# Attention normalization moved from VectorE to GpSimd, with the raw value sum copied out by ScalarE and a coarser reciprocal transfer

## The edit

ScalarE copies the unnormalized value sum from `O` into a new SBUF tile `osum` at the end of the first quarter, and TensorE's next query projection waits for this copy. GpSimd multiplies `osum` with the reciprocal row, three times, into the tiles that VectorE and ScalarE wrote before: the rounded high part, the full-precision upper half, and the copy of that half that is stacked for the second matmul; its subtraction for the low part stays. VectorE's multiplication and ScalarE's two copies are gone. The reciprocals are taken one quarter earlier (`u == 1`). They are written to DRAM in the order partition, quarter, so that each partition writes 16 bytes in a row instead of four times 4 bytes, and GpSimd reads the row with a stride that puts them back in order. SyncE issues the load of the weights for two steps ahead before the two reciprocal transfers of its step, and no longer after them.

```diff
@@ attention @@
+        osum = sb("osum", [P, BLK])
...
@@ block.sync @@
             def body(g, b, h, par):
+                if exists(g + 2):
+                    load(g + 2, two_on[h] if not isinstance(g, int) else dram["weff_h"][(h + 2) % NH], par)
                 if exists(g - 1):
                     last = 1 - par
                     sp.wait_ge(recip_ready, g)
-                    with nc.allow_non_contiguous_dma(reason="512 numbers, turned from columns into a row"):
-                        sp.dma_start(dram["row"][last].rearrange("(u p) -> p u", p=P),
-                                     recip[:, last * UN:(last + 1) * UN]).then_inc(recip_out, 16)
+                    sp.dma_start(dram["row"][last].rearrange("(p u) -> p u", u=UN),
+                                 recip[:, last * UN:(last + 1) * UN]).then_inc(recip_out, 16)
                     sp.wait_ge(recip_out, 16 * g)
                     sp.dma_start(recip_row[last][:], dram["row"][last].partition_broadcast(P)).then_inc(row_in[last], 16)
-                if exists(g + 2):
-                    load(g + 2, two_on[h] if not isinstance(g, int) else dram["weff_h"][(h + 2) % NH], par)
@@ block.gpsimd @@
                 if exists(g - 2):
-                    pool.wait_ge(onorm_high, 2 * g - 3)
+                    if not isinstance(g, int) or exists(g - 1):
+                        pool.wait_ge(wv_split, g)
+                    pool.wait_ge(row_in[par], 16 * turns(g - 2, par))
+                    pool.wait_ge(o_out, g - 1)
+                    if not isinstance(g, int) or g >= 3:
+                        pool.wait_ge(wv_done, g - 2)
+                    turned = lambda tile: tile.rearrange("k (u p) -> k u p", u=UN)
+                    row = recip_row[par][:].rearrange("k (p u) -> k u p", u=UN)
+                    nc.gpsimd.tensor_tensor(turned(onormH[:]), turned(osum[:]), row, ALU.mult).then_inc(onorm_high, 1)
+                    nc.gpsimd.tensor_tensor(turned(onorm[0:KVL, :]), turned(osum[0:KVL, :]), row[0:KVL],
+                                            ALU.mult).then_inc(onorm_high, 1)
+                    pool.wait_ge(onorm_high, 2 * g - 2)
+                    nc.gpsimd.tensor_tensor(turned(onormLH[KVL:P, :]), turned(osum[0:KVL, :]), row[0:KVL],
+                                            ALU.mult).then_inc(onorm_ready, 1)
+                    pool.wait_ge(onorm_ready, g - 1)
                     nc.gpsimd.tensor_tensor(onormLH[0:KVL, :], onorm[0:KVL, :], f32(onormH[0:KVL, :]),
                                             ALU.subtract).then_inc(onorm_low, 1)
@@ block.tensor @@
                 def next_queries():
                     if not isinstance(g, int) or g >= 2:
-                        pe.wait_ge(onorm_ready, g - 1)
+                        pe.wait_ge(o_out, g - 1)
@@ block.scalar @@
                 for u in range(UN):
+                    if u == 0 and two:
+                        if not isinstance(g, int) or g >= 3:
+                            act.wait_ge(onorm_ready, g - 2)
+                        act.wait_ge(pv_done, g - 1)
+                        nc.scalar.activation(osum[:], O[:], ACT.Copy).then_inc(o_out, 1)
                     if u == 1 and on and exists(g + 1):
                         high_q(g + 1, h + 1 if not isinstance(g, int) else (h + 1) % NH, 1 - par)
...
-                    if u == 0 and two:
-                        if not isinstance(g, int) or g >= 3:
-                            act.wait_ge(wv_done, g - 2)
-                        act.wait_ge(onorm_ready, g - 1)
-                        nc.scalar.activation(onormH[:], onorm[:], ACT.Copy).then_inc(onorm_high, 1)
-                    if u == 1 and two:
-                        nc.scalar.activation(onormLH[KVL:P, :], onorm[0:KVL, :], ACT.Copy).then_inc(onorm_high, 1)
@@ block.vector @@
                 for u in range(UN):
-                    if u == 0 and two:
-                        dve.wait_ge(pv_done, g - 1)
-                        dve.wait_ge(row_in[par], 16 * turns(g - 2, par))
-                        if not isinstance(g, int) or g >= 3:
-                            dve.wait_ge(wv_done, g - 2)
-                        v.tensor_tensor(onorm[:], O[:], recip_row[par][:], ALU.mult).then_inc(onorm_ready, 1)
-                    if u == 1 and on and exists(g + 1):
-                        low_q(g + 1, h + 1 if not isinstance(g, int) else (h + 1) % NH, 1 - par)
-                    if u == 2 and one:
+                    if u == 1 and one:
                         dve.wait_ge(probs_ready, 4 * g)
                         if not isinstance(g, int) or g >= 3:
                             dve.wait_ge(recip_out, 16 * (g - 2))
+                            dve.wait_ge(onorm_ready, g - 2)
                         v.reciprocal(recip[:, (1 - par) * UN:(2 - par) * UN],
                                      rs[:, (1 - par) * UN:(2 - par) * UN]).then_inc(recip_ready, 1)
+                    if u == 1 and on and exists(g + 1):
+                        low_q(g + 1, h + 1 if not isinstance(g, int) else (h + 1) % NH, 1 - par)
```

More of the change, by code:

```diff
@@ L527, in attention @@
                  "wv_split", "onorm_high", "onorm_low", "ffn_in", "row_ready", "bo_added", "projected0", "summed0",
-                 "stats0", "std0_done", "q_filled", "q_high", "q_low")
+                 "stats0", "std0_done", "q_filled", "q_high", "q_low", "o_out")
         (bv_in, ones_set, scores_ready, max_ready, shift_ready, probs_ready, x_filled, high_out, low_out,
@@ L531, in attention @@
          wv_split, onorm_high, onorm_low, ffn_in, row_ready, bo_added, projected0, summed0,
-         stats0, std0_done, q_filled, q_high, q_low) = (sem(n) for n in names)
+         stats0, std0_done, q_filled, q_high, q_low, o_out) = (sem(n) for n in names)
         ident = keep["ident"]
```

## The computation

```python
q_c = hidden_size @ Wq_c.T + bq_c                        # 192 wide
q = (q_c @ Wq_up.T + bq_up)                              # 32 heads x 192
kv = hidden_size @ Wkv_c.T + bkv_c                       # 64 latent + 64 rope
...
scores = jnp.einsum('bhqd,bhkd->bhqk', q, k) / np.sqrt(Q_HEAD)
attn = jax.nn.softmax(scores, axis=-1)
o = jnp.einsum('bhqk,bhkv->bhqv', attn, v)
out = jnp.einsum('bhsv,Hv->bsH', o, Wo) + bo
```

## Baseline

| | |
|---|---|
| median of 3 executions | 3141.04 us (3134.56 to 3143.93) |
| profiled execution, its own time | 3140.14 us |
| span of its profile | 3138.5 us, 36938 instructions |
| TensorE: matmul busy / weight load busy | 2249.6 us (72%) / 1759.9 us (56%) |
| VectorE busy | 1706.5 us (54%) |
| ScalarE busy | 1467.1 us (47%) |
| GpSimd busy | 516.1 us (16%) |
| granted TensorE clock, mean | 0.837 of full speed |
| `recip_row<-row_scratch`, 256 KB, x128, issue to landing | 5.1 us |
| `weff<-weff_scratch`, 192 KB, x128, issue to landing | 5.0 us |
| first and last reciprocal instruction start at | 115.9 us and 2999.9 us |

### One profiled run, no edit

The page is one execution under the profiler, slowest core; times in us unless marked ns, Lnnn a source line. Parts: engine busy times, 40 slices in busy tenths (PEclk is TensorE's granted clock), DMA queues, the critical chain, the costliest instruction groups (busy, mean ns, idle before and its releaser), DMA issues. The chain is left out here.

```text
span 3138.5 us, 36938 instructions
## 1 busy us (share of the span) xinstructions
PE 2249.6 (72%) x11014; PEld 1759.9 (56%) x11014; DVE 1706.5 (54%) x2716; ACT 1467.1 (47%) x2616; POOL 516.1 (16%) x831
## 2 busy tenths in 40 slices
PE   8776767677776767676767677676767676676769
PEld 7555555555555555555655555555555555554557
DVE  6555555555555555554555555555555555554555
ACT  4454544444444445454444444444545444444434
POOL 3111111111111111111111111111211111111130
PEclk9888888878887888888888878887888888788789
DMA  5201010000001000101010010001010110101011
GB/s 205 74 21 26 21 26 21 22 25 21 27 20 27 20 27 20 26 21 26 22 24 24 21 26 20 27 20 27 21 27 21 26 21 20 27 20 26 18 56 45
DMA packets 123461, 95.20 MB, mean 30 GB/s; under 512 B 75008, under 2 KB 97568, under 8 KB 123424
## 3 DMA queue, kind: packets, MB, share of 16 engines
q1 hardware_dynamic: 119328, 86.33, 10.7%
q0 software_dynamic: 4096, 8.40, 1.0%
HBM read 83.95 MB, written 10.75 MB: 30 GB/s over the span
## 5 line engine op out<-in xcount | busy, mean ns | idle before, releaser
L766 ACT ACTIVATE PTH<-X 128x512 fp32r<-128x512 f32 x1024 | 565.7, 595 | 475.4 <-PE X L675 469.5
L817 DVE TENSOR_TENSOR PTL<-X,PTH 128x512 f16<-128x512 f32 x1024 | 664.6, 684 | 124.0 <-ACT PTH L766 119.8
L662 PE MATMUL O<-qaH,weff 128*128 128x512 f32 x128 | 100.2, 783 | 836.4 <-DVE onorm L849 822.1
L833 DVE TENSOR_REDUCE mx<-S 128x1 f32<-128x1024 f32 x512 | 622.9, 1217 | 57.8 <-PE S L695 57.5
L675 PE MATMUL X<-ident,prob 128*128 128x128 f32 x4096 | 628.9, 304 | 18.2 <-DVE PTL L817 15.6
L675 PEld LDWEIGHTS X<-ident,prob 128*128 128x128 f32 x4096 | 556.5, 160 | 144.5 <-issue 95.2
L849 DVE TENSOR_TENSOR onorm<-O,recip_row 128x512 f32<-128x512 f32 x128 | 88.5, 691 | 981.5 <-DMA recip_row<-row_scratch 981.5
L781 ACT ACTIVATE prob<-S,shift 128x1024 f32<-128x1024 f32 x512 | 572.1, 1117 | 0.0
L662 PEld LDWEIGHTS O<-qaH,weff 128*128 128x128 f32 x128 | 36.6, 286 | 890.1 <-DMA weff<-weff_scratch 797.4
L693 PE MATMUL S<-kvTH,qeH 128*128 128x512 f32 x1024 | 478.1, 467 | 1.6 <-DVE qeL L822 1.6
L798 ACT ACTIVATE onormH<-onorm 128x512 fp32r<-128x512 f32 x128 | 80.7, 631 | 805.0 <-DVE onorm L849 805.0
(11 more groups left out here) (201 smaller groups left out, 2139.4 us busy)
## 6 DMA issues: line engine op xcount, KB each, us to landing
recip_row<-row_scratch SPq DMA_DIRECT2D x128, 256.0 KB, 5.1
weff<-weff_scratch SPq DMA_DIRECT2D x128, 192.0 KB, 5.0
wv<-in_wv POOLq DMA_DIRECT2D x128, 64.0 KB, 2.1
raw<-in_raw SPq DMA_DIRECT2D x8, 772.0 KB, 6.6
weff_scratch<-w_split SPq DMA_DIRECT2D x8, 768.0 KB, 4.9
x<-in_x SPq DMA_DIRECT2D x4, 1024.0 KB, 6.8
x_all<-in_x SPq DMA_DIRECT2D x3, 1024.0 KB, 6.6
out<-y SPq DMA_DIRECT2D x3, 1024.0 KB, 4.2
```

Source lines behind the costliest of these rows:

```text
L662: mm(O[:], w[:, 0, :], keep["qaH"][:, tok], start=True, stop=False)
L766: nc.scalar.activation(PTH[p][:, part:part + 4, unit * P:(unit + 1) * P], X[:, k % 2, :].rearrange("p (k c) -> p k c", k=4), ACT.Copy).the ...
L817: v.tensor_tensor(PTL[p][at], X[:, k % 2, :].rearrange("p (k c) -> p k c", k=4), f32(PTH[p][at]), ALU.subtract).then_inc(low_out, 1)
L833: v.reduce_max(mx[:, col:col + 1], S[:, u % 2, :], AX.X).then_inc(max_ready, 1)
```

## Expected

TensorE's 6.5 us wait per 22.7 us step for the late reciprocal row was taken as the bound. Saving 5.4 us of pause plus half-clock work, less give-back and waits, made 127 x 6.9 = 880 us less: 2260 us, between 2180 and 2460.

## On the chip

Change in run time: -36.7%.

The changed kernel takes 1985.48 us (median of four executions; 1983.84 to 1988.07), beside 3138.28 us for the kernel before, also of four. The ratio is 0.6326, with a 95% interval of 0.6313 to 0.634. That is 1153 us less, and faster than the whole predicted range of 2180 to 2460 us.

The account below looks back on a forecast made before the run.

Parts of the forecast that it names:

- That the row of reciprocals came late because of the 4-byte write: Attention stage: the 4-byte DRAM write takes 8.8 us before the broadcast, which takes 5 us more, so the row is late.
- That the gain comes from taking the row off TensorE's path, by ScalarE's copy: Before the query projection: TensorE waits for ScalarE's exponential and copy instead of the row, saving 5.4 of 6.5 us a step.
- That TensorE would still pause 1.1 us for the copy: Before the query projection: waiting for ScalarE's exponential and a copy of about 0.7 us leaves about 1.1 us of pause.
- That ScalarE's and VectorE's chain would give back 0.6 us in the second quarter: Second quarter of a step: ScalarE's and VectorE's chain takes back some 0.6 us of the full-clock saving.
- another 0.5 us should be added for waits between engines: Each attention step: 0.5 us added for waits between engines that the prediction does not see.
- The sum itself: Attention step: 7.5 us less gives 15.3 us; 0.5 us is added for waits; 127 x 6.9 us = 880 us less.
- The work at half clock: TensorE after the pause: full clock saves 1.1 us on the projection, 0.6 us on transposes, 1.0 us on scores.
- That the clock would stay full: TensorE in the attention stage: with so short a pause, full clock throughout, where before some 6 us ran at half clock.
- That the floor of a step is four quarters of 3.4 us: Attention step: the full-clock quarters of 3.4 us set a floor of 13.6 us.
- That GpSimd would be in time: GpSimd's normalization: three more passes of about 1.27 us; four passes end near 9 us, TensorE wants them near 11.7.
- The warning that they could cost twice as much: GpSimd's strided reads at twice the time would delay the last matmul some 2 us a step, to about 2500 us.
- That the weights would be early: DMA load of the query projection's weights, issued ahead of the reciprocal transfers: they land almost a step early.

## Review

### Why the prediction was wrong

The prediction gave 2260 us, in a range of 2180 to 2460 us; the kernel takes 1985 us. The direction was right. The size was too small by 275 us, 2.2 us in each of 127 steps. More than half of that is a pause of TensorE for ScalarE's copy that the prediction kept and the changed kernel does not have.

**The main cause of the gain is the write of the reciprocals to DRAM, in pieces of 16 bytes and no longer of 4.** Alone, put into the kernel before with nothing else changed, it takes the time from 3090.62 us to 1997.62 us. Before, the step was as long as a loop through the DMA queue. The timeline of the kernel before has its ends:

```profile
1240.65 0.69 DVE L849 TENSOR_TENSOR onorm<-O,recip_row 128x512 f32<-128x512 f32 x1 [7.78 <-DMA recip_row<-row_scratch]
...
1248.99 0.17 DVE L856 RECIPROCAL recip<-rs 128x4 f32<-128x4 f32 x1
...
1263.32 0.69 DVE L849 TENSOR_TENSOR onorm<-O,recip_row 128x512 f32<-128x512 f32 x1 [7.43 <-DMA recip_row<-row_scratch]
```

That is 8.3 us from VectorE's multiplication to the reciprocal, 9.0 us to the end of the write, and 5.3 us to the landing of the broadcast row and the next multiplication: 22.7 us. TensorE stood still for 6.5 us of that and did the next 6.3 us of work at about half clock. With the write at 1.4 us instead of 8.8 us the loop measures 13.2 us (7.4, 1.6 and 4.2 us, read in one step of the run with the short write alone), less than TensorE's own 13.6 us of work, and TensorE becomes the limit.

The short write is not the only way to most of the gain. With the early reciprocals, the early weights and the copy, but the write still in 4-byte pieces, the kernel took 2036.97 us, beside 3083.28 us: GpSimd waits 5.6 us a step for the row and has that time to spare. So in the whole change the two ways overlap, and of what the other three parts add to the short write the runs show only 12 us (1997.62 against 1985.48 us, not measured side by side).

Step by step:

- *That the row of reciprocals came late because of the 4-byte write: right.* With nothing but the pieces changed, the 8.8 us for the write became 1.4 us, and between 300 and 1700 us VectorE never waits more than 0.5 us for the row.
- *That the gain comes from taking the row off TensorE's path, by ScalarE's copy: neither needed nor enough alone.* With the copy and GpSimd's normalization alone, and the transfers as before, the kernel took 3060.79 us, against 3090.62 us: 1%. The query projection then waited 6.1 us a step for its weights (381.2 us in 63 steps), which stood in the same queue behind the same 8.4 us write. Added to the early weights and reciprocals, the copy does bring something without the short write: 2036.97 us with it, 2437.38 us without. Which of the two it needs was not tried. The transfers alone, without the copy, took 1999.19 us. That is 0.646 of the kernel before, beside 0.633 for the whole change; the time of the kernel before itself differed by 1.5% between the two measurements, so the two are not told apart.
- *That TensorE would still pause 1.1 us for the copy: wrong, a misreading of the diff.* In the prediction the copy stood behind ScalarE's exponential; it stands at the beginning of the quarter, and between 300 and 1700 us TensorE never waits for it. With the copy moved to where the prediction had it, the kernel took 2150.63 us and a step 14.94 us, with a pause of 1.05 us: the term was sized right for a program that was not this one. This step accounts for 1.28 us of the 2.2 us.
- *That ScalarE's and VectorE's chain would give back 0.6 us in the second quarter, and that another 0.5 us should be added for waits between engines: both wrong.* In the changed kernel TensorE was busy in all 1400 us from 300 to 1700 us. Even with the copy where the prediction had it, TensorE had only 0.24 us more of busy time a step, and the copy was its only wait. These two terms are the other 0.9 us: the predicted step was 15.8 us, and the run with the moved copy has 14.94 us.
- *The sum itself* has a slip: its terms give a step of 15.2 us and not 15.3 us, and 7.0 us saved in the end and not 6.9 us. The work at half clock was put at a loss of 2.7 us a step, and it was 2.4 us on average. The pause was 6.6 us and not 6.5 us, of which 1.04 us and not 1.1 us stay with the copy at the quarter's end. These nearly cancel.
- *That the clock would stay full: right.* The granted clock is 1.00 over the whole stage and 0.992 over the span. The stretch behind the old pause shrank from 6.34 to 3.43 us. Before, the first matmul of the query projection took 787 to 796 ns in each of 110 steps between 300 and 2800 us, and in the changed kernel it takes 391 to 398 ns. The Trainium skill, in "TensorE: Matmul & The Clock Gate", section "HAM oscillation — how this bites in real kernels", describes a loop whose DMA wait in every turn makes each turn begin at half clock. The trace of the kernel before agrees, with a granted clock of 0.50 behind the pause and those durations in every step.
- *That the floor of a step is four quarters of 3.4 us, 13.6 us: right*, and it was the answer. The measured step is 13.66 us.
- *That GpSimd would be in time: right*, with its three strided passes at 1.54 to 1.56 us and not the 1.27 us of before. Its four passes end at 1004.56 us in the timeline, and TensorE first reads them at 1008.49 us. The warning that they could cost twice as much did not come true.
- *That the weights would be early: right, but it was not needed.* With the short write and the weights issued last, no wait for them is among the waits of the trace.

With the earlier reciprocals and weights alone, and the long write left, the kernel took 2437.38 us, beside 3083.28 us: the same loop at 17.2 us, its first link, from the multiplication to the reciprocal, 3.3 us instead of 8.3 us.

The Trainium skill says in "DMA: Bandwidth & Descriptors", section "Rules for kernel authors", that a last dimension that is not contiguous becomes one descriptor per element, and advises to rearrange. The packet count agrees: 123,461 with 4-byte pieces and 74,308 with pieces of 16 bytes, which is 384 fewer in each of 128 steps, but for one packet. The runs do not separate the number of the pieces from their size or from where in DRAM they land, as all three changed together.

### What to carry to other kernels

When an engine waits once in every turn of a loop, follow the wait all the way round, from the last thing it waited for back to itself. The turn is as long as the sum of those links, and cutting one link shortens it until another loop or an engine's own work sets the turn. Here 7.4 us came off the write and 5.0 us off the first link, each in a run of its own. A part of the change that only moves a consumer off one link can fall on the next transfer in the same queue, as the copy alone did (1% gained). When the links fall below the limiting engine's own work, the step is that work: take the floor from a stretch in which the engine never waits, and add a wait only where a named instruction causes it, having read its exact place in the program of its engine.

### What the runs showed of the hardware

- A write of 2 KB from SBUF to DRAM took 8.4 to 10.6 us as 512 pieces of 4 bytes, from its issue to that of the broadcast that waits for it, in the steps read. As 128 pieces of 16 bytes it took 1.4 us in the median and 3.5 us at most in the changed kernel: a quarter of the pieces in a sixth of the time.
- In the means of the pages, reading one operand with a step of 16 bytes made GpSimd's multiplication of 128 x 512 elements take 1.56 us instead of 1.29 us, and VectorE's, which reads its other operand from PSUM in the same order as before, 1.08 us instead of 0.69 us. The Trainium skill gives half as much again per element for reads with such steps on GpSimd, in "GPSIMD Engine Reference", section "Performance pitfalls for Q7 kernels". Here, with one of two operands read so, it was 21%.
- A pause of TensorE of 1.05 us once a step left the granted clock at 1.00. With the early reciprocals and weights alone, the stretch behind a pause of 3.06 us was at 0.63, and that behind one of 0.86 us at 1.00.
